# x brought by rounding transfers on GpSimd's queue instead of staging and casts on VectorE

**Profile.** One profiled execution on the slowest core, in us unless ns is written; L12 is line 12 of the kernel. 1 busy time (PEld: TensorE's weight loads), 2 busy tenths in 40 slices (PEclk: granted clock), 3 DMA queues, 4 the chain that ended last, 5 costly groups with the idle time before them and its releaser, 6 DMA issues.

```text
span 967.1 us, 13568 instructions; the slowest of 8 cores (964.7 to 967.1 us)
## 1 busy us (share of the span) xinstructions
PE 905.6 (94%) x4308; PEld 425.3 (44%) x4308; DVE 585.0 (60%) x726; ACT 412.5 (43%) x622; POOL 257.4 (27%) x203
## 2 busy tenths in 40 slices
PE   0567999999999999999999999999999999999994
PEld 0334744444444444444444444444444444444442
DVE  1465685555545444454399796967556575754874
ACT  4037455544545554555430323434343341524554
POOL 0000414533333333333479994000000000000000
PEclk9998999999999999999999999999999999999997
DMA  8999999999999999997861535766557373766387
GB/s 275 337 343 335 335 336 339 339 336 344 342 334 340 342 341 334 338 344 262 238 205 66 154 117 180 247 196 230 176 176 235 112 236 110 239 186 198 104 344 312
DMA packets 56119, 250.46 MB, mean 259 GB/s; under 512 B 8176, under 2 KB 24560, under 8 KB 29168
## 3 DMA queue, kind: packets, MB, share of 16 engines
q1 hardware_dynamic: 46544, 181.43, 55.7%
q10 hardware_dynamic: 9504, 68.16, 21.4%
HBM read 224.40 MB, written 16.78 MB: 249 GB/s over the span
## 4 chain that ended last, share of the span: by engine, by line
PE 79%; DMA 12%; DVE 5%; issue 2%; ACT 1%; SPq 1%; DVEq 0%; POOL 0%; ACTq 0%; POOLq 0%
PE ps L892 45%; PE ps L831 34%; DMA ring<-mk 8%; DMA hbuf<-xk 2%; DVE hbuf L447 1%; DVE hbuf L425 1%; DMA ring<-pk 1%; ACT ring L734 1%; DVE bmr L403 1%; DVE ring L438 1%; DVE hbuf L431 0%; SPq L282 0%; ACT ring L703 0%; DVE bmr L408 0%; SPq L275 0%
## 5 line engine op out<-in xcount | busy, mean ns | idle before, releaser
L831 PE MATMUL ps<-xbuf,ring 128*128 128x512 bf16 (+1 forms) x2208 | 456.3, 370 | 47.3 <-DVE xbuf L418 34.3
L892 PE MATMUL ps<-ring,hbuf 128*128 128x512 bf16 x2048 | 443.2, 379 | 1.4 <-ACT ring L734 1.4
L831 PEld LDWEIGHTS ps<-xbuf,ring 128*128 128x128 bf16 x2208 | 218.7, 100 | 284.3 <-issue 58.3
L892 PEld LDWEIGHTS ps<-ring,hbuf 128*128 128x128 bf16 x2048 | 200.3, 98 | 243.1 <-issue 3.1
L703 ACT ACTIVATE ring<-ring,bm 128x512 bf16<-128x512 f32 (+1 forms) x304 | 172.2, 642 | 82.4 <-DMA ring<-w 68.2
L408 DVE TENSOR_REDUCE bmr<-ring 128x2 f32<-128x2048 int32 x52 | 118.6, 2282 | 142.7 <-DMA ring<-mk 142.6
L734 ACT CAST ring<-ring 128x2048 bf16<-128x2048 int32 x64 | 121.4, 1900 | 168.3 <-PE ps L892 91.3
L438 DVE TENSOR_SCALAR ring<-ring,shs 128x2048 int32<-128x2048 int32 x64 | 88.3, 1408 | 111.6 <-DMA ring<-pk 111.6
L365 POOL TENSOR_TENSOR acc<-acc,hbuf 128x512 f32<-128x512 f32 x64 | 76.5, 1196 | 202.4 <-DVE hbuf L431 202.4
L369 POOL TENSOR_TENSOR acc<-acc 128x512 f32<-128x512 f32 x64 | 84.9, 1327 | 132.6 <-ACT acc L711 132.6
L711 ACT ACTIVATE acc<-hbuf 128x512 f32<-128x512 bf16 x64 | 39.5, 622 | 108.1 <-DVE hbuf L431 102.5
(11 more groups left out here) (39 smaller groups left out, 166.4 us busy)
## 6 DMA issues: line engine op xcount, KB each, us to landing
ring<-mk SPq DMA_DIRECT2D x64, 1024.0 KB, 14.7
ring<-pk ACTq DMA_DIRECT2D x64, 1024.0 KB, 7.4
ring<-w SPq DMA_DIRECT2D x52, 1024.0 KB, 14.3
hbuf<-xk SPq DMA_DIRECT2D x16, 1024.0 KB, 19.9
out<-ring SPq DMA_DIRECT2D x14, 1024.0 KB, 5.8
ring<-w SPq DMA_DIRECT2D x24, 512.0 KB, 16.9
xbuf<-ring SPq DMA_DIRECT2D x256, 32.0 KB, 4.7
acc<-szb SPq DMA_DIRECT2D x8, 768.0 KB, 4.7
```

The lines of the kernel that those rows point to most:

```text
L831: i = e.matmul(ps[bank1(v, h)][:, s0: s0 + sn], wm_w(v, c), xt(h, c)[:, s0: s0 + sn], start=(c == 0), stop=(c == C - 1), skip_group_check= ...
L892: i = e.matmul(ps[BANK2[j]][:, 0:HW], h_tok(h, v, j % 4), slab(v), start=(v == 0), stop=(v == C - 1), skip_group_check=True)
```

**Old kernel.**

- median of 3 runs: 968.5 us (968.23 to 969.58)
- profiled execution: 968.68 us, span 967.1 us (slowest core)
- spans of the 8 cores: 964.7 to 967.1 us, granted clock 0.991 to 0.993
- TensorE busy: 905.6 us, 94% of the span
- VectorE, ScalarE, GpSimd busy: 585.0, 412.5, 257.4 us
- casts of x on VectorE: 16, 20.1 us

**Task.**

```python
x0 = L0_attn_data                                # (2, 4096, 4096) f32
block_mask = mask.reshape(nb, 32, kb, 32).sum((1, 3)) > 0
w1 = weight * repeat(block_mask, 32, 32)         # 4096 x 4096 f32
x1 = layernorm(x0 + einsum('bsk,nk->bsn', x0, w1))
w2 = (unpack_int4(weight_packed) - zero_point) * scale
out = layernorm(x1 + einsum('bsi,oi->bso', x1, w2) + bias)
```

**Change tried.** x is brought by 16 transfers on GpSimd's queue, f32 in memory and bf16 in xbuf, issued ahead of GpSimd's first work without any waits. A transfer now covers 4 contraction blocks and 512 tokens. The casts and staging slots are gone, the matmuls of the first four tiles are all 512 wide and wait on the transfers themselves, and the order of work of the first tiles on TensorE, VectorE and ScalarE is another one. The host lays x out to match.

```diff
--- before.py
+++ after.py
@@ -65,7 +65,6 @@
         nm2 = E(nc.sbuf_tensor("nm2", [128, 8], F32))
         ring_bf = ring.bitcast(BF16)
         ring_i = ring.bitcast(I32)
-        hst = hbuf.bitcast(F32)
         x_i = xbuf.bitcast(I32)
         x_f = xbuf.bitcast(F32)
         h_i = hbuf.bitcast(I32)
@@ -158,10 +157,12 @@
         def junk(t):
             return bf_at(8192 + 2048 * t, HW)
 
+        FIRST = ((0, 0), (1, 0), (2, 0), (0, 1), (1, 1), (2, 1), (3, 0), (3, 1))
+
         def idx(v, h):
 
             if v < NV0:
-                return NV0 * h + v
+                return FIRST.index((v, h))
             if v < C - 4:
                 return 2 * v + h
             return 2 * (C - 4) + 4 * h + (v - (C - 4))
@@ -199,9 +200,10 @@
         def q_of(v, j):
             return q_wq[2 * wslot(v, j) + j % 2] if v < NQ else q_w[wslot(v, j)]
 
-        def x_stage(u):
-
-            return hst[:, 8192 + 2048 * (u % 4): 8192 + 2048 * (u % 4 + 1)]
+        def x_cols(h, k):
+
+            o = C * HW * h + 4 * HW * k
+            return xbuf[:, o: o + 4 * HW]
 
         def bank1(v, h):
             return idx(v, h) % 8 if v < NV0 else (2 * v + h) % 8
@@ -216,7 +218,7 @@
             return E(nc.semaphore(name))
 
         q_sh = sem("q_shift")
-        q_x = [sem("q_x%d" % i) for i in range(4)]
+        q_x = [sem("q_x%d" % i) for i in range(NXU)]
         q_m = [sem("q_mask%d" % i) for i in range(3)]
         q_wq = [sem("q_w_quarter%d" % i) for i in range(6)]
         q_w = [sem("q_w%d" % i) for i in range(3)]
@@ -229,7 +231,6 @@
         s_red = sem("s_mask_reduced")
         s_ra = sem("s_mask_reduced_by_scalar")
         s_bm = sem("s_block_mask")
-        s_xc = sem("s_x_cast")
         s_rt = sem("s_x_regrouped")
         s_wf = sem("s_w_masked")
         s_g1 = sem("s_gemm1")
@@ -269,11 +270,6 @@
                 e.dma_start(out=i32_at(RB_MR + 8192 * (i % 3), 2048),
                             in_=t_mk.ap()[i // 2, i % 2]).then_inc(q_m[i % 3], 16)
 
-            def load_x(u):
-                if u >= 4:
-                    e.wait_ge(s_xc, u - 3)
-                e.dma_start(out=x_stage(u), in_=t_xk.ap()[u]).then_inc(q_x[u % 4], 16)
-
             def load_w(v, j):
                 i = whalf(v, j)
                 if i >= 3:
@@ -317,16 +313,8 @@
                                 "p (u b w) -> p u b w", u=2, b=4)[:, :, b, :]
                             ).then_inc(q_tr[k], 16)
 
-            load_tile(0)
-            for u in range(8):
-                load_x(u)
-            load_tile(1)
-            for u in range(8, 12):
-                load_x(u)
-            load_tile(2)
-            load_tile(3)
-            for u in range(12, 16):
-                load_x(u)
+            for v in range(NV0):
+                load_tile(v)
             for v in range(NV0, C):
                 load_tile(v)
                 if v == 8:
@@ -354,6 +342,9 @@
 
         @blk.gpsimd
         def _(e):
+
+            for u in range(NXU):
+                e.dma_start(out=x_cols(u // 8, u % 8), in_=t_xk.ap()[u]).then_inc(q_x[u], 16)
             e.memset(acc[:, 0: 2 * SC], 0.0).then_inc(s_az, 1)
             e.wait_ge(s_az, 1)
 
@@ -410,16 +401,9 @@
                 e.tensor_scalar(bm[:, 2 * i: 2 * i + 2], bmr[:, 2 * i: 2 * i + 2],
                                 0.0, None, ALU.is_gt).then_inc(s_bm, 1)
 
-            def cast_x(u):
-                P, g = u // 4, u % 4
-                e.wait_ge(q_x[u % 4], 16 * (u // 4 + 1))
-                dst = bass.AP(xbuf, C * HW * (P // 2) + 8 * g * HW + 256 * (P % 2),
-                              [[2 * C * HW, 128], [HW, 8], [1, 256]])
-                e.tensor_copy(dst, x_stage(u).rearrange("p (c s) -> p c s", c=8)).then_inc(s_xc, 1)
-
             def regroup_x(h, q):
-
-                e.wait_ge(s_xc, NXU if h == 1 else 4 + 4 * (q // 2))
+                for k in range(8):
+                    e.wait_ge(q_x[8 * h + k], 16)
                 o = C * HW // 2 * h + 64 * q
                 pat = [[C * HW, 128], [1, 64], [HW // 2, C]]
                 e.transpose(bass.AP(h_i, o, pat), bass.AP(x_i, o, pat)).then_inc(s_rt, 1)
@@ -558,39 +542,30 @@
             e.memset(one1[:], 1.0).then_inc(s_cst, 1)
             e.memset(epsk[:], 1e-5 * KAPPA * KAPPA).then_inc(s_cst, 1)
             e.memset(epsc[:], 1e-5).then_inc(s_cst, 1)
-            reduce_mask(0)
-            reduce_mask(1)
-            for u in range(8):
-                cast_x(u)
-            reduce_mask(2)
-            reduce_mask(3)
+            for i in range(4):
+                reduce_mask(i)
             regroup_x(0, 0)
             regroup_x(0, 1)
-            for u in range(8, 12):
-                cast_x(u)
             reduce_mask(4)
             reduce_mask(5)
             regroup_x(0, 2)
             regroup_x(0, 3)
+            evict(0)
+            evict(1)
             reduce_mask(6)
             reduce_mask(7)
-            evict(0)
-            evict(1)
             evict(2)
-            for u in range(12, 16):
-                cast_x(u)
+            regroup_x(1, 0)
             reduce_mask(8)
             reduce_mask(9)
-            evict(3)
-            regroup_x(1, 0)
             regroup_x(1, 1)
             reduce_mask(10)
             reduce_mask(11)
             regroup_x(1, 2)
             regroup_x(1, 3)
+            for i in range(3, 6):
+                evict(i)
             reduce_mask(12)
-            evict(4)
-            evict(5)
             reduce_mask(13)
             evict(6)
             evict(7)
@@ -749,7 +724,8 @@
                              accum_out=st2[:, 16 * j + 8 + n: 16 * j + 9 + n]).then_inc(s_q2, 1)
 
             e.wait_ge(s_cst, 5)
-            squares = {3: (0, 1, 2), 4: (3,), 6: (4,), 7: (5,), 8: (6, 7, 8), 9: (9, 10, 11)}
+            squares = {3: (0, 1), 4: (2,), 6: (3,), 7: (4,), 8: (5, 6, 7), 9: (8, 9, 10),
+                       10: (11, 12, 13)}
             for v in range(C):
                 if v < NS:
                     sum_mask(2 * v)
@@ -827,19 +803,19 @@
 
         @blk.tensor
         def _(e):
-            def g1(v, c, h, s0=0, sn=HW):
-                i = e.matmul(ps[bank1(v, h)][:, s0: s0 + sn], wm_w(v, c), xt(h, c)[:, s0: s0 + sn],
+            def g1(v, c, h):
+                i = e.matmul(ps[bank1(v, h)][:, 0:HW], wm_w(v, c), xt(h, c),
                              start=(c == 0), stop=(c == C - 1), skip_group_check=True)
-                if c == C - 1 and s0 + sn == HW:
+                if c == C - 1:
                     i.then_inc(s_g1, 1)
-
-            def pair1(v, P, g):
-
-                for c in range(8 * g, 8 * g + 8):
-                    g1(v, c, P // 2, 256 * (P % 2), 256)
 
             def half1(v, h, g):
                 for c in range(8 * g, 8 * g + 8):
+                    g1(v, c, h)
+
+            def unit1(v, h, k):
+
+                for c in range(4 * k, 4 * k + 4):
                     g1(v, c, h)
 
             def run1(v, h):
@@ -897,25 +873,29 @@
 
             e.wait_ge(s_cst, 5)
             e.wait_ge(s_wf, wchunk(0, 3) + 1)
-            for u in range(8):
-                e.wait_ge(s_xc, u + 1)
-                pair1(0, u // 4, u % 4)
+            for k in range(8):
+                e.wait_ge(q_x[k], 16)
+                unit1(0, 0, k)
             for g in range(4):
                 e.wait_ge(s_wf, wchunk(1, g) + 1)
                 half1(1, 0, g)
+            for k in range(4):
+                e.wait_ge(q_x[8 + k], 16)
+                for v in range(2):
+                    unit1(v, 1, k)
             for g in range(4):
-                e.wait_ge(s_xc, 8 + g + 1)
-                pair1(0, 2, g)
-                pair1(1, 2, g)
-            for v in range(2, NV0):
-                for g in range(4):
-                    e.wait_ge(s_wf, wchunk(v, g) + 1)
-                    half1(v, 0, g)
-                    pair1(v, 2, g)
+                e.wait_ge(s_wf, wchunk(2, g) + 1)
+                half1(2, 0, g)
+                if g < 2:
+                    half1(2, 1, g)
+            for k in range(4, 8):
+                e.wait_ge(q_x[8 + k], 16)
+                for v in range(3):
+                    unit1(v, 1, k)
             for g in range(4):
-                e.wait_ge(s_xc, 12 + g + 1)
-                for v in range(NV0):
-                    pair1(v, 3, g)
+                e.wait_ge(s_wf, wchunk(3, g) + 1)
+                half1(3, 0, g)
+                half1(3, 1, g)
             for v in range(NV0, NP):
                 run1_pieces(v)
             for i in range(2 * NP, 61):
@@ -994,7 +974,7 @@
         xT = x[SC * cix: SC * (cix + 1)].T
         m = dict(shared)
         m["xk"] = np.ascontiguousarray(
-            xT.reshape(128, 4, 8, 4, 256)[kbp].transpose(3, 1, 0, 2, 4)).reshape(16, 128, 2048)
+            xT.reshape(128, 8, 4, 2, 512)[kbp].transpose(3, 1, 0, 2, 4)).reshape(16, 128, 2048)
         in_maps.append(m)
     return in_maps
 
```

**After the run.** Slower: a run takes 0.58% more time than it did.

The changed kernel takes 974.17 us (median; 973.62 to 976.25) against 968.37 us before: ratio 1.0058, 95% interval 1.0046 to 1.0071, so it is slower by 0.6%. The die medians of the spans stood at 965.0 and 965.3 us before; after, all cores lie between 971.5 and 972.5 us.

A forecast was written before the change was run, and what follows sets the result against it. TensorE sets the time once fed, and its start waits for bytes. Start loss falling from 61 to 55 us, about -5 us in sum, gave 963.5 us; predicted 964 us, range 956 to 981.

The forecast's parts named there:

- That the start is bound by bytes, and that their sum does not change: Kernel start: waits for 16.8 MB of x and 16.8 MB for tiles 0 to 3, needing 100 us; bytes left alone.
- That the casts on VectorE are worth little: VectorE at the start: 16 casts, 20 us, are removed, but only the last 1.2 us lies on the path.
- That x gets 55 to 60% of the rate and is there at 88 to 95 us: DMA at the start: x on its own queue is never held back by staging; its share of the rate was assumed.
- Rounding on the way: x's transfers: if rounding slows them, each 3 us of delay adds 3 us; slower overall got chance 0.39.
- That TensorE would have only tile 3's last 16 matmuls left when tile 3's weights land: TensorE, first four tiles: weights land last near 104 us, masked at 107, with 3.4 us of matmuls remaining.
- 110.4 us for the end of the first four tiles: TensorE at the start: 110.4 less 256 x 0.215 gives 55 us lost, against 61 before.
- the sum of -5 us: Whole kernel: 55 us lost at the start against 61 before, about -5 us in sum, giving 963.5 us.
- The arrival of tile 3: Weights at the start: tile 3's land last, near 104 us, and are masked at 107.
- The path named for slower, x landing last at 104 us, for 973 us: Kernel start: queues share equally, 180 matmuls remain behind x, 65 us lost, 4 more than before; slower overall got 0.39.

**Why the prediction was wrong.**

The forecast was 964 us, faster; measured were 974.2 us, slower by 0.58%. Step by step:

- **That the start is bound by bytes, and that their sum does not change: right.** The read rate at 25 to 50 us is 336 GB/s before and 340 after, and tile 4's weights are masked at 120.3 us before and 121.3 us after.
- **That the casts on VectorE are worth little: not settled.** VectorE has 16 us less work and the kernel is slower all the same, but no run took out the casts alone.
- **That x gets 55 to 60% of the rate and is there at 88 to 95 us: right.** It had 58% between 25 and 75 us, and 8.37 of its 8.39 MB were there at 90 us. Rounding on the way cost no read rate: plain f32 transfers on the same queue read the same 4.96 MB in those 25 us. The Trainium skill, "DMA: Bandwidth & Descriptors", section "Queues, rings and completion order", has each DMA engine go round the queues that have work, one packet of several descriptors from each; where the packets of both queues hold equally many rows, that rule gives equal numbers of rows, and the trace agrees.
- **That TensorE would have only tile 3's last 16 matmuls left when tile 3's weights land: here it failed.** It gave 110.4 us for the end of the first four tiles, and the sum of -5 us hung on it. The arrival of tile 3 was nearly right (masked at 109.0, forecast 107). What was left out is the delay of tile 2, whose weights share the rate with x as well. TensorE takes up tile 2's first quarter at 82.9 us instead of 78.0, and at that moment both kernels have 160 full matmuls left, 34 us of work, so even without a further stop the four tiles could not end before 117 us. On seven cores the way from there to tile 4 takes 37 to 39 us, as before. And TensorE goes by its program: the matmuls on x12 to x15, the last four of x's 16 transfers, stand behind the last quarter of tile 2's weights, masked on core 4 only at 96.5 us (82.3 before), with 120 matmuls, 25.8 us, left and not 16. Tile 4 begins at about 124 instead of 115.8 us there, and 5 us late on most cores. For the wait for an eviction that follows on six cores the sum had no term.
- **The path named for slower, x landing last at 104 us, for 973 us: the time is close, the mechanism is not the one that happened.** All but the last 0.02 MB of x was there at 90 us, 14 us sooner; the weights were late. That the time fits is luck.

**The main cause** of the slower time: on a queue of its own x takes 198 of the 340 GB/s early on, the weights come later (tile 2's first quarter is taken up 5 us later, all of tiles 2 and 3 are masked 14 us later on core 4), and with 34 us of work still to do at that point in either kernel tile 4 begins 5 us later on most cores and 8 us on the slowest. On six of the eight cores TensorE then waits another 1.2 to 2.0 us for an eviction that VectorE's new order has put behind two masks. This is read from the traces. With x moved to GpSimd's queue as plain f32 and nothing else changed, the kernel before went to 981.5 us (ratio 1.0135), so the split costs time by itself, though in that kernel partly through a wait for a cast that the changed kernel does not have. How much each of the changed kernel's other parts wins or loses was not run apart.

**Why the single repairs did not help.** A second bound lies right behind the first. The changed order makes tile 5 wait for the eviction of tile 0's second half, which stands behind two regroupings and the masks that land at 122 and 124 us, and so comes at 134 to 136 us. With 24 matmuls put ahead of tile 2's last quarter TensorE reached tile 5 about 1 us sooner in the middle of the eight cores (0.8 us later to 3.1 sooner), because it had hardly been idle behind tile 2's first quarter, and then waited for that eviction on all eight, 0.4 to 3.1 us; on the two cores with the longest waits the clock fell as well, which cost 1.8 us more on one of them: 975.2 us. Holding x12 to x15 back for tile 2's weights only made x late instead, and TensorE ran into the same eviction, at 135.3 us on the slowest core: 974.4 us. With the 24 matmuls ahead and one regrouping moved into VectorE's idle gap the time fell to 971.4 us (ratio 1.0033), and no core waited for the eviction. What is left to the kernel before, 2.8 us, lies where the first loss does: tile 4 still begins at 118.8 to 120.8 us, against 115.6 to 116.7 before. Whether the moved regrouping alone would help the changed kernel is not settled: it would take away the wait of six cores, but the slowest one had none. The run meant for this changed more of VectorE's order, starved tile 4 and took 975.8 us.

**What to carry to other kernels.**

Here a second queue brought no bandwidth, as the engines were full already (336 GB/s before, 340 after); it changed the order in which bytes arrive, and whatever stood on the first queue came later. When you forecast from arrival times, go through the consuming engine's program in order and count what stands behind each late arrival, the first one above all, and not behind the last one only. And when a change that visibly removes a wait leaves the time alone, look for the next wait at that engine: two bounds within a few microseconds hide each other, and both must move. Look for it on every core, and compare a core with itself: the slowest core of the changed kernel was one of two that did not show the second wait.

**What the runs showed of the hardware.**

- The profile's packets are nearly all one row of a transfer: 16 transfers of 128 rows, 2048 in all, made 2304. Two busy queues, one issued by SyncE and one by GpSimd, moved nearly equal numbers of packets, 683 to 689 and 660 to 655 in two stretches of the changed kernel, and 675 to 681 without rounding. So the bytes split by row size: x's 8 KB of f32 beside a mix of 8 KB masks and 4 KB weight quarters made 58 to 42.
- Rounding transfers were paid by what they read: 2 x 2.48 MB in 25 us, as plain f32 (4.96 MB), and the reads from memory over the whole program are 224.40 MB with either. The profile's GB/s counts what arrives and fell to 241 at a full read rate of 340.
- After a stop of 2.95 us in the first GEMM the clock fell as well, and 13 matmuls took 4.59 instead of 2.8 us: the stop cost 4.7 us in all. In the same run the clock also fell on the core that stopped for 3.12 us, and stayed at 1.00 on the six that stopped for 0.4 to 1.9 us.
